# Swaps of q, residual loads and stores of tiles issued from ScalarE's queue instead of SyncE's

**Profiler page.** One profiled execution on the slowest core, in us unless ns is written; L12 is line 12 of the kernel. 1 busy time (PEld: TensorE's weight loads), 2 busy tenths in 40 slices (PEclk: granted clock), 3 DMA queues, 4 the chain that ended last, 5 costly groups with the idle time before them and its releaser, 6 DMA issues. The chain is left out here.

```text
span 937.1 us, 21120 instructions
## 1 busy us (share of the span) xinstructions
PE 854.3 (91%) x7504; PEld 501.8 (54%) x7504; DVE 785.9 (84%) x1467; ACT 727.3 (78%) x964; POOL 398.0 (42%) x831
## 2 busy tenths in 40 slices
PE   6866777899999999999999999999999999999998
PEld 5743553445555555555555555555555555555565
DVE  4978999888989898898989898988898989889621
ACT  3665898787879787888888887888887979888722
POOL 3974552333444342534343343333443435243452
PEclk9986997799999999999999999999999999999999
DMA  6695999999999999999999999999999999999900
GB/s 189 181 226 106 183 198 167 170 179 164 180 181 180 184 178 189 176 182 184 182 175 183 184 184 182 172 187 181 187 178 173 191 184 176 177 173 181 183 9 12
DMA packets 580762, 160.43 MB, mean 171 GB/s; under 512 B 559664, under 2 KB 579632, under 8 KB 580656
## 3 DMA queue, kind: packets, MB, share of 16 engines
q1 hardware_dynamic: 576000, 151.85, 94.2%
q10 hardware_dynamic: 4656, 7.22, 2.6%
HBM read 14.30 MB, written 2.10 MB: 17 GB/s over the span
## 5 line engine op out<-in xcount | busy, mean ns | idle before, releaser
L651 ACT ACTIVATE ints<-kept,bias,s_all 128x2048 uint16<-128x2048 f32 x171 | 357.8, 2093 | 85.4 <-DMA turns<-ints 42.1
L801 DVE CUSTOM_DVE_ANT_0 kept<-X,zero,mx 128x1024 f32<-128x1024 f32 x256 | 327.6, 1280 | 42.2 <-DVE mx L801 30.0
L801 DVE CUSTOM_DVE_ANT_0 kept<-X,zero 128x1024 f32<-128x1024 f32 x256 | 311.5, 1217 | 24.7 <-ACT ints L651 15.0
L525 POOL TENSOR_SCALAR bias<-mx,nsq_all 128x1 f32<-128x1 f32 x256 | 69.3, 271 | 419.2 <-DVE mx L801 410.0
L1014 PE MATMUL X<-k_cols,q_cols 64*128 64x512 bf16 x512 | 203.3, 398 | 26.6 <-DVE mx L801 18.3
L1014 PE MATMUL X<-k_cols,q_swap 64*128 64x512 bf16 x512 | 203.3, 398 | 21.8 <-DVE mx L801 20.1
L651 ACT ACTIVATE early<-kept,bias,s_all 128x2048 uint16<-128x2048 f32 x85 | 177.9, 2093 | 38.8 <-POOL bias L525 25.0
L1141 PE MATMUL OB<-d_w,h_both 128*128 128x256 f32 (+1 forms) x544 | 153.5, 400 | 0.0
L1108 PE MATMUL FU<-gu_w,xn_t 128*128 128x352 f32 x384 | 137.2, 480 | 2.2 <-DVE h_both L891 2.1
L1054 PEld LDWEIGHTS OB<-v_rows,turns 128*128 128x128 f16 x2736 | 91.6, 96 | 87.3 <-issue 86.7
L1100 PE MATMUL FG<-gu_w,xn_t 128*128 128x352 f32 x384 | 138.0, 482 | 0.0
(11 more groups left out here) (139 smaller groups left out, 912.1 us busy)
## 6 DMA issues: line engine op xcount, KB each, us to landing
turns<-ints SPq DMA_TRANSPOSE x342, 3.3
k_cols<-kept SPq DMA_DIRECT2D x16, 256.0 KB, 5.1
q_swap<-q_cols SPq DMA_DIRECT2D x32, 128.0 KB, 2.7
early<-early SPq DMA_TRANSPOSE x170, 3.3
gu_w<-in_w_gate ACTq DMA_DIRECT2D x4, 528.0 KB, 5.5
gu_w<-in_w_up ACTq DMA_DIRECT2D x4, 528.0 KB, 6.2
xr<-in_ctx SPq DMA_DIRECT2D x16, 128.0 KB, 3.8
h_both<-in_x ACTq DMA_DIRECT2D x4, 512.0 KB, 5.0
```

The source lines that it names most:

```text
L525: pool.tensor_scalar(bias[:, U % 4:U % 4 + 1], mx[:, U % 4, 1:2], nsq_all[:, U // HEADS, U % HEADS:U % HEADS + 1], LN255, ALU.mult, ALU.ad ...
L651: act.activation(E[U % EXPS][:, :], S[U % 2], ACT.Exp, bias=bias[:, U % 4:U % 4 + 1], scale=s_all[:, t, s:s + 1], accum_out=acc_all[:, t, ...
L801: dve.tensor_tensor_reduce(out=S[U % 2][:, HALF * half:HALF * (half + 1)], in0=X[half][:, :], in1=zero[:, :].broadcast_to([P, HALF]), scal ...
```

**Old kernel.**

- median of 3 runs: 941.07 us (939.65 to 943.84)
- profiled execution, its own time: 938.94 us
- its span: 937.1 us, mean granted TensorE clock 0.965
- TensorE matmul busy: 854.3 us (91%)
- VectorE busy: 785.9 us (84%)
- ScalarE busy: 727.3 us (78%)
- GpSimd busy: 398.0 us (42%)
- SyncE's data queue (q1): 576000 packets, 151.85 MB
- ScalarE's data queue (q10): 4656 packets, 7.22 MB

**Computes.**

```python
q = fq_sym(heads(ln(x) @ Wq + bq) * scale)         # fake-quantised, 16 heads
k, v = fq_sym(heads(ctx @ Wkv + bkv))
attn = softmax(q @ k.T)                             # 2048 x 2048 for each head
attn = fq_unsigned(attn)                            # round(attn / (rowmax / 255))
x = x + tanh(g_xattn) * ((attn @ v) @ Wp + bp)
h = ln(x)
top2 = renormalised top 2 of softmax(h @ Wr)
y = sum_e top2[e] * (silu(h @ gate_e) * (h @ up_e)) @ down_e      # 8 experts of 176
y = y + sigmoid(h @ w_sh) * (silu(h @ sh_gate) * (h @ sh_up)) @ sh_down   # 704
x = x + tanh(g_ffn) * y
```

**Modification.** The plain transfers `swap_q`, `load_residual` and `store` move from SyncE's program into ScalarE's, each right behind the exponential of a unit (swap at s = 2, store at 6, load at 12; before, 1, 6 and 10). The waits ahead of them move with them. SyncE's queue keeps the transposing transfers, the loads of the down weights and the set-up, the first swap included.

```diff
 # SyncE
             def swap_q(t):
                 sp.wait_ge(s_qe, t + 1)
-                if t >= 2:
-                    sp.wait_ge(s_xs, 2 * HEADS * (t - 1))
                 for g in range(2):
                     sp.dma_start(q_swap[t % 2][64 * g:64 * g + 64, :, :], ...)
-            def load_residual(n): ...
-            def store(n): ...
-            for t in range(TILES + 3):
+            for t in range(TILES):
                 for s in range(HEADS):
-                    if real(t):
-                        for half in range(2):
-                            turn_ints(HEADS * t + s, half)
+                    for half in range(2):
+                        turn_ints(HEADS * t + s, half)
                     if t == 0 and s % 3 == 2 and s < 12:
                         load_down(s // 3)
-                    if s == (1 if t else 8) and real(t + 1):
-                        swap_q(t + 1)
-                    if s == 6 and real(t - 3):
-                        store(t - 3)
-                    if s == 10 and real(t):
-                        load_residual(t)
 # ScalarE
+            def swap_q(t):
+                act.wait_ge(s_qe, t + 1)
+                if t >= 2:
+                    act.wait_ge(s_xs, 2 * HEADS * (t - 1))
+                for g in range(2):
+                    act.dma_start(q_swap[t % 2][64 * g:64 * g + 64, :, :],
+                                  q_cols[64 - 64 * g:128 - 64 * g, :, bass.ts(t, P)]).then_inc(s_qx[t % 2], 16)
+            def load_residual(n):
+                wait(act, s_out[n % XRING], 16 * (n // XRING))
+                act.dma_start(xr[:, n % XRING, :], x[n]).then_inc(s_xl[n % XRING], 16)
+            def store(n):
+                act.wait_ge(s_fi, n + 1)
+                act.dma_start(out[n], xr[:, n % XRING, :]).then_inc(s_out[n % XRING], 16)
                     if real(t):
                         exp_row(t, s)
+                    if s == (2 if t else 9) and real(t + 1):
+                        swap_q(t + 1)
+                    if s == 6 and real(t - 3):
+                        store(t - 3)
+                    if s == 12 and real(t):
+                        load_residual(t)
```

More of the change, by code:

```diff
@@ L378, in turn_ints @@
                     F16)).then_inc(s_tr[slot], 16)
[L380 to L388, removed]
-            for t in range(TILES + 3):
+            for t in range(TILES):
                 for s in range(HEADS):
-                    if real(t):
-                        for half in range(2):
-                            turn_ints(HEADS * t + s, half)
+                    for half in range(2):
+                        turn_ints(HEADS * t + s, half)
                     if t == 0 and s % 3 == 2 and s < 12:
                         load_down(s // 3)
-                    if s == (1 if t else 8) and real(t + 1):
-                        swap_q(t + 1)
-                    if s == 6 and real(t - 3):
-                        store(t - 3)
-                    if s == 10 and real(t):
-                        load_residual(t)
-            for i in range(XRING):
-                sp.wait_ge(s_out[i], 16 * (TILES // XRING))
         @block.gpsimd
@@ L722, in _ @@
                 attend(t)
+            for i in range(XRING):
+                act.wait_ge(s_out[i], 16 * (TILES // XRING))
         @block.vector
```

**Predicted.** The prediction took TensorE and SyncE's queue, both nearly full in the attention stretch, as bounds: at most 1.9 us a tile, about 29 us over 15 tiles. Taking 40%, 0.75 us a tile or 11 us, gave 930 us, between 914 and 945 us.

**After the run.** The edit hardly moved the run time (-0.39%).

The changed kernel takes 936.11 us (median of 20 runs, 929.04 to 939.17), the kernel before 937.93 us (20 runs, 933.99 to 943.84). The ratio is 0.9961, with a 95% interval of 0.9945 to 0.9978: the changed kernel is a little faster, by 0.4% or 3.7 us by the ratio (2.1 to 5.2 us by its interval). The two medians lie only 1.8 us apart.

A forecast was written before the change was run, and what follows sets the result against it.

The forecast's parts named there:

- the term of 0.75 us a tile: Attention tiles: 40% of the at most 1.9 us a tile that can be won, 0.75 us a tile or 11 us.
- SyncE's queue is nearly full: Attention stretch: SyncE issues 43.7 us of transfers per 49.7 us tile; 6.0 us left hold gaps and waits for slots.
- TensorE is the other limit, at most 1.9 us a tile can be won: Attention stretch: TensorE is busy 48.07 of 50 us, so a perfect feed saves at most 1.9 us a tile, about 29 us.
- The prediction's way to an unchanged time: Attention loop: TensorE alone paces it and SyncE's waits are only its echo; chance 0.26 of staying within 0.5%.
- ScalarE absorbs the four issues: ScalarE's queue, busy 42.17 of 50 us: four added issues a tile cost 1.4 to 2.4 us, most of this absorbed.
- the moved waits are met long before ScalarE comes to them: ScalarE's program: waits moved along with the plain transfers should be met long before ScalarE reaches them; no size given.
- The moved 2.4 us no longer hold the transposing transfers: SyncE's queue: the change takes 2.4 us of 49.7 from SyncE, so the transposing transfers come sooner.
- The 40%: Share taken of the at most 1.9 us a tile, as TensorE's other waits remain: 0.75 us a tile.
- The way to a slower time, ScalarE's exponentials delayed by the issues: Issues behind an exponential delay the next: 2.4 us a tile, 40% reaching TensorE, adds about 15 us, 956 us; chance 0.16.

**Why the prediction was right in its direction and too large by a factor of three or more.**

The prediction said 930 us, 11 us won; the time is 936.11 us against 937.93 us, a ratio of 0.9961 (0.9945 to 0.9978): about 3.7 us won by the ratio, 1.8 us by the medians. The step that failed is the term of 0.75 us a tile: the prediction took the time of the moved issues as gone from SyncE's queue, and did not reckon that a swap issued from ScalarE's queue lengthens the transposing issues beside it. The term measured 0.47 us.

**The main cause of the small gain.** Moving the plain transfers to ScalarE's queue took 2.66 us of issues and 0.64 us of short gaps out of each tile (49.80 us) of SyncE's queue, which was full. (A swap is the pair of plain transfers, 256 KB, that copies a tile's q with its halves exchanged.) 1.31 us came back, because the transposing transfers' issues got longer (43.64 to 44.95 us a tile) when a transfer from the other queue was under way beside them, and 1.51 us became waits. Only 0.47 us a tile were left. With the swaps of tiles 2 to 15 left out of the changed kernel, the transposing issues fell back to 43.75 us and the time to 0.9827 (0.9794 to 0.986) of the kernel before. The swap lengthens the two transposing issues beside it by 1.20 us, about what its own two issues had taken in SyncE's queue (2 x 0.62 us).

The trace shows the longer issues at one place. SyncE's issues in the kernel before, around a swap (start, us, and how many issues the line joins):

```profile
495.60 2.62 SPq L377 DMA_TRANSPOSE turns<-ints  x2
498.32 1.31 SPq L361 DMA_DIRECT2D q_swap<-q_cols  x2
499.72 2.71 SPq L377 DMA_TRANSPOSE turns<-ints  x2
```

SyncE's issues in the changed kernel, around the same swap:

```profile
494.74 2.65 SPq L375 DMA_TRANSPOSE early<-early  x2
497.48 3.73 SPq L375 DMA_TRANSPOSE turns<-ints  x2
```

ScalarE in the changed kernel at that time:

```profile
497.61 2.09 ACT L630 ACTIVATE ints<-kept,bias,s_all 128x2048 uint16<-128x2048 f32 x1
497.67 1.32 ACTq L639 DMA_DIRECT2D q_swap<-q_cols  x2
499.61 0.19 ACT L630 ACTIVATION_READ_ACCUMULATOR ints<-kept,bias,s_all 128x1 f32 x1
```

The two transposing issues at 497.48 us take 3.73 us instead of 2.65 us while ScalarE issues the swap for 1.32 us: the swap left the queue, and most of its time did not. The exponential beside it takes its usual 2.09 us.

The Trainium skill ("DMA: Bandwidth & Descriptors", section "Issuing engines are not separate DMA queues") says that transfers from different engines run on the same 16 DMA engines and interleave, and that starting them from several engines "will only save the time on the sequencer it takes to initiate the DMA, which is usually small relative to the DMA itself". The first half agrees with this trace, where the swap's issue from the other queue lengthened the transposing ones by 1.20 us; the second half does not fit the transposing transfers here, whose issue of 1.29 us is a large part of the 3.4 us to their landing and fills SyncE's queue.

A second limit stands close behind. Without these swaps the tile fell to 48.79 us, 1.01 us and not 3.30 us below the kernel before, because waits in SyncE's queue grew from 0.33 to 2.77 us a tile. VectorE's waits for ScalarE, 13.1 us between 230 and 880 us in the kernel before, were down to 1.7 us there. This points to VectorE, but no run shows it.

Point by point:

- **SyncE's queue is nearly full: right.** The prediction's working, with median issues, had 43.7 us of issues and 6.0 us of gaps and waits; the single issues add up to 46.30 us and the gaps to 3.51 us, of which only 0.33 us are waits. In the kernel before issues and least gaps thus take 49.48 of 49.80 us a tile. With the swap's issues doubled there, 1.25 us a tile more, the kernel took 1.019 (1.0156 to 1.0225) of its time, 18 us.
- **TensorE is the other limit, at most 1.9 us a tile can be won: wrong as to the limit.** With half of the up projection left out, 4.3 us of TensorE a tile (half of the 137.2 us that its matmuls take in the kernel before, over 16 tiles), the kernel before took 0.9926 (0.9896 to 0.9955) and its tile 49.68 us: some 7 us, 2.9 us of them behind the attention, for some 69 us of TensorE's work. 96% busy did not mean that TensorE set the pace. The 1.9 us themselves were never reached: without the swaps 1.01 us a tile were won, without the swaps and half of the up projection 1.38 us. The prediction's way to an unchanged time, that TensorE alone paces the loop, is therefore not why so little was won.
- **ScalarE absorbs the four issues: right in the main.** They take 2.0 us a tile, within the predicted 1.4 to 2.4 us, and nearly all run beside an exponential. ScalarE's busy time between 230 and 830 us went from 503.98 to 507.71 us, with more units done in it. That the moved waits are met long before ScalarE comes to them did not hold for 5 of the 13 stores during the attention: these start 2.1 to 2.3 us after their exponential started and end 0.4 to 0.5 us after it ended.
- **The moved 2.4 us no longer hold the transposing transfers: wrong, and this is the step that made the sum too large.** The term, 40% of TensorE's idle 1.9 us a tile, so 0.75 us, measured 0.47 us in the profile, and about 0.2 us by the timed runs (3.7 us over 16 tiles). The 40% was a choice; with the swaps of tiles 2 to 15 left out 1.01 us were won. 1.20 us a tile of the swap came back in the two transposing issues beside it. The loads and the stores, which are now issued in 0.34 us instead of 0.57 us, lengthen the issue beside each by 0.16 to 0.17 us in the mean.
- **The way to a slower time, ScalarE's exponentials delayed by the issues: not seen as a loss.** The delay came in the other queue.

What the 1.51 us of new waits in SyncE's queue wait for is settled in part. Some of them wait for the exponentials themselves: between 230 and 880 us SyncE's waits for ScalarE went from 0.4 us in the kernel before (first line) to 9.2 us in the changed kernel, about 0.7 us a tile.

```profile
SPq L375 <- ACT ints L651: 0.4, 1, 0.4
```

```profile
SPq L373 <- ACT ints L630: 6.5, 14, 0.9
SPq L373 <- ACT early L630: 2.7, 7, 0.9
```

In the changed kernel, with longer gaps of 1.84 us a tile, neither leaving out half of the up projection (1.52 us, tile 49.20 us) nor, in addition, a shorter product on VectorE (1.69 us, tile 49.44 us) took the waits away. Shorter exponentials and score copies, again with half of the up projection left out, did bring the longer gaps from 1.52 to 0.99 us a tile and the kernel from 0.9877 to 0.982 of the one before, with intervals (0.9843 to 0.991, 0.9772 to 0.9867) that overlap. A fourth buffer for the integers, which would test whether their return paces the exponentials, was not tried.

**What to carry to other kernels.**

Before a transfer is moved to another engine's queue, ask whether it leaves the queue only or also the path behind it; beside this back-to-back stream of transposing transfers the swap, issued from another queue in 1.32 us, lengthened their issues by 1.20 us, a load or store by 0.16 to 0.17 us, and only leaving the swap out (here 1.3%) was a real saving. Read a full queue by adding issues and least gaps over a tile, since the page does not count issues as busy. A matmul engine at 96% is a suspect and not yet the pace: take some of its work away and see whether the tile gets shorter.

**What the runs showed that was not expected.**

The long transposing issues of the kernel before have another companion. Of its 384 transposing issues in tiles 3 to 14, 29 took over 1.8 us where the median is 1.29 us; at each of these a packet of 16,384 bytes of an instruction queue was under way or had ended less than 0.5 us before. The 291 issues without any instruction packet so near took 1.29 us in the mean, the 93 with one 1.59 us; of these the 54 beside a packet of 16,384 bytes took 1.80 us. The page of the kernel before shows how few and large these are:

```profile
q8 instruction: 60, 0.98, 0.4%
```

That is 0.4% of the engines' time, and 93 issues with 0.30 us more each are 28 us over 12 tiles, 2.3 us a tile, most of the time that the transposing issues take above their least. The coincidence is read from the trace; no run removed the fetches. The Trainium skill ("Runtime: NRT & Kernel Launch", section "Instruction fetch mechanics") says that instructions come in blocks of 16 KiB by the sequencer's own DMA queue, at a cost that is "mostly hidden". The packets of 16,384 bytes agree. Whether the cost is hidden for the engine that fetches was not looked at here; for the transposing transfers of this trace the coincidence speaks against it.
